# Queries bank by bank in twelve steps, first keys in four banks, and weights read during the values

### Which function is being tuned?

```python
xn = layernorm(x)
x  = x + gnn(xn, edges) + mix(xn)
x  = x + ffn(layernorm(x))          # int8 product

# mix: linear attention, 12 heads of 64
q, k, v = split(xn @ W_qkv + b_qkv)
qf, kf  = phi(q), phi(k)            # phi(t) = t + 1 if t > 0 else exp(t)
y = (qf @ (kf.T @ v)) / max(qf @ kf.sum(0), 1e-6)
mix = y @ W_out + b_out

# gnn: two graph-attention layers (4 heads, then 1)
xr = xn @ W[r]                      # for each edge type r
alpha = leaky_relu(xr[type, dst] @ q + xr[type, src] @ k, 0.2)
out[dst] += softmax_over_dst(alpha) * xr[type, src]
```

### Which lines change?

The queries are made one bank after another (eighteen matmuls to each), two banks to a step and twelve steps, each step with one count and three weight tiles; exponentials and outputs of a step are placed one step later in the programs of ScalarE and VectorE. The split weight tiles have six buffers in place of three. The first half of the keys uses four banks and four staging tiles in place of two, and the table sums are issued after the fifth product in place of the sixth. The reads of q, k, the biases and the first four weight tiles are issued ahead of the values' stores, and GpSimd splits q and k after the eighth value window.

```diff
-        ev_m = [place(f"ev_m{j}", [P, CW], F32, 169600 + 1536 * j) for j in range(2)]
+        ev_m = [place(f"ev_m{j}", [P, CW], F32, 166400 + 1536 * j) for j in range(4)]
...
-        wt = [place(f"wt{j}", [P, D], F32, (148480 if j < 3 else 76864) + 3072 * j) for j in range(6)]
-        wt_hi = [place(f"wt_hi{j}", [P, D], F16, 75776 + 1536 * j) for j in range(3)]
-        wt_lo = [place(f"wt_lo{j}", [P, D], F16, 80384 + 1536 * j) for j in range(3)]
-        qk = place("qk", [P, K6, 2, 2 * H], F16, 158016)
-        qk2 = place("qk2", [P, K6, 2, 2], F16, 158272)
+        wt = [place(f"wt{j}", [P, D], F32, (67584, 86080, 89152, 92224, 148480, 151552)[j]) for j in range(6)]
+        wt_hi = [place(f"wt_hi{j}", [P, D], F16, (75776 if j < 3 else 155376) + 1536 * j) for j in range(6)]
+        wt_lo = [place(f"wt_lo{j}", [P, D], F16, (80384 if j < 3 else 159984) + 1536 * j) for j in range(6)]
+        qk = place("qk", [P, K6, 2, 2 * H], F16, 95552)
+        qk2 = place("qk2", [P, K6, 2, 2], F16, 95744)
...
+            sp.wait_ge(ln_done, NB)
+            sp.dma_start(qkn[:, :, 0, :], q1.rearrange("(k p) h -> p k h", p=P), allow_slow_non_contiguous=True).then_inc(qk_ready, 16)
+            sp.dma_start(qkn[:, :, 1, :], k1.rearrange("(k p) h -> p k h", p=P), allow_slow_non_contiguous=True).then_inc(qk_ready, 16)
+            sp.dma_start(qkn2[:, :, 0:1], q2.rearrange("(k p) h -> p k h", p=P), allow_slow_non_contiguous=True).then_inc(qk_ready, 16)
+            sp.dma_start(qkn2[:, :, 1:2], k2.rearrange("(k p) h -> p k h", p=P), allow_slow_non_contiguous=True).then_inc(qk_ready, 16)
+
+            sp.dma_start(ocol[:, :], bo.rearrange("(p c) -> p c", c=K6)).then_inc(bias_in, 16)
+            sp.dma_start(o2col[:, :], b2.rearrange("(p c) -> p c", c=K6)).then_inc(bias_in, 16)
+            sp.dma_start(bcol[:, :], bf.rearrange("(p c) -> p c", c=K6)).then_inc(bias_in, 16)
+            for t in range(4):
+                wq_load(t)
...
-            with pool.Fori(0, W_Q) as w:
+            with pool.Fori(0, W_V + 8) as w:
...
+            def keys(n, bank, j):
+
+                act.activation(ev_m[j][:, :], ps[:, bank, 0:CW], ACT.Relu, scale=-1.0).then_inc(kv_m, 1)
+                act.wait_ge(kv_m, n + 1)
+                act.activation(ev_m[j][:, :], ev_m[j][:, :], ACT.Exp, scale=-1.0).then_inc(kv_e, 1)
+
+            for n in range(NB):
+                act.wait_ge(g_done, n + 1)
+                if n >= 4:
+                    act.wait_ge(kv_out, n - 1)
+                keys(n, 4 + n % 4, n % 4)
+            w_hi_part(2)
...
+                if t >= 6:
+                    act.wait_ge(wt_used, t - 5)
+                act.activation(wt_hi[t % 6][:, :], wt[t % 6][:, :], ACT.Copy, scale=SPLIT).then_inc(wt_hi_done, 1)
+
+            def exponential(n):
+
+                g, q = n % NRG, n // NRG
+                act.wait_ge(q_done, n + 1)
+                if n >= NRG:
+                    act.wait_ge(q_out, n - NRG + 1)
+                act.activation(q_m[g][:, :], ps[:, g, 0:RG], ACT.Relu, bias=nbq[:, q:q + 1], scale=-1.0).then_inc(q_mm, 1)
+                act.wait_ge(q_mm, n + 1)
+                act.activation(q_m[g][:, :], q_m[g][:, :], ACT.Exp, scale=-1.0).then_inc(q_ee, 1)
 
             act.wait_ge(bq_done, 1)
...
+            for h in range(NHQ):
+                if h >= 1:
+                    exponential(2 * h - 2)
+                    exponential(2 * h - 1)
+                    late_out(W_Q + h - 1)
+                for t in range(3 * h, 3 * h + 3):
+                    wt_high(t)
+                if h == NHQ // 2:
+                    w_hi_part(C_O)
+            for n in range(2 * NHQ - 2, 2 * NHQ):
+                exponential(n)
+            late_out(W_Q + NHQ - 1)
+            w_hi_part(C_O + 1)
+            act.wait_ge(wt_used, WT_TILES)
...
-            def query_block(q, more=True):
-
-                wa = W_Q + QW * q
-                for k in range(K6):
-                    wt_low(6 * q + k, k)
-                    if k == 2:
-                        count_part(wa + 1)
-                for g in range(NRG):
-                    n = q * NRG + g
-                    dve.wait_ge(q_ee, n + 1)
-                    dve.scalar_tensor_tensor(sub(QF, q)[:, g * RG:(g + 1) * RG], ps[:, g, 0:RG], sub(bq1, q), q_m[g][:, :],
-                                             ALU.add, ALU.max).then_inc(q_out, 1)
-                if more:
-                    count_part(wa + QW)
-
-            count_part(W_Q)
-            dve.wait_ge(ct_out[0], 16 * (3 * NB // 2 + 2) + 16)
-            dve.wait_ge(ct_out[1], 16 * (3 * NB // 2 + 1) + 16)
+                dve.scalar_tensor_tensor(wt_lo[k][:, :], wt[k][:, :], SPLIT, wt_hi[k][:, :], ALU.mult, ALU.subtract).then_inc(wt_lo_done, 1)
+
+            def query_out(n):
+
+                g, q = n % NRG, n // NRG
+                dve.wait_ge(q_ee, n + 1)
+                dve.scalar_tensor_tensor(QF[:, q, g * RG:(g + 1) * RG], ps[:, g, 0:RG], bq1[:, q:q + 1], q_m[g][:, :],
+                                         ALU.add, ALU.max).then_inc(q_out, 1)
+
             dve.wait_ge(bq_done, 1)
-            query_block(0)
-            w_lo_part(5)
-            with dve.Fori(1, K6 - 1) as q:
-                query_block(q)
-            query_block(K6 - 1, False)
+            for h in range(NHQ):
+                count_part(W_Q + h)
+                if h == 0:
+                    dve.wait_ge(ct_out[0], 16 * (3 * NB // 2 + 2) + 16)
+                    dve.wait_ge(ct_out[1], 16 * (3 * NB // 2 + 1) + 16)
+                if h >= 1:
+                    query_out(2 * h - 2)
+                    query_out(2 * h - 1)
+                for t in range(3 * h, 3 * h + 3):
+                    wt_low(t, t % 6)
+                if h == 1:
+                    w_lo_part(5)
+            for n in range(2 * NHQ - 2, 2 * NHQ):
+                query_out(n)
...
-                if i >= 2:
-                    pe.wait_ge(kv_out, i + 1)
-                product(0, xt_hi, xt_lo, i, 6 + i % 2, True).then_inc(g_done, 1)
+                if i >= 4:
+                    pe.wait_ge(kv_out, i - 1)
+                product(0, xt_hi, xt_lo, i, 4 + i % 4, True).then_inc(g_done, 1)
                 if i == 1:
                     table_rows()
-                if i == 5:
+                if i == 4:
...
             pe.wait_ge(ct_ev, W_S + 1)
-            for c in range(2):
-                cc = C_Q + c
-                pe.wait_ge(w_lo_done, cc + 1)
-                for fb in range(3):
-                    wa = W_Q + QW * (3 * c + fb)
-                    of_w = [window(pe, wa + u) for u in range(QW)]
-                    for k in range(K6):
-                        if k == 3:
-                            count_window(wa, 6, *of_w[0])
-                        t = 6 * (3 * c + fb) + k - 2
-                        if t == 0:
-                            pe.wait_ge(kvd_done, 2)
-                            pe.wait_ge(qk_ready, 70)
-                        if t >= 0:
-                            wq_tile(t)
-                        w_h, w_l = w_hi[cc % 2][:, k, fb * P:(fb + 1) * P], w_lo[cc % 2][:, k, fb * P:(fb + 1) * P]
-                        for step, (w, t) in enumerate(((w_h, xt_hi), (w_h, xt_lo), (w_l, xt_hi))):
-                            for g in range(NRG):
-                                n = (3 * c + fb) * NRG + g
-                                if k == 0 and step == 0 and n >= NRG:
-                                    pe.wait_ge(q_out, n - NRG + 1)
-                                last = pe.matmul(ps[:, g, 0:RG], w, t[:, k, g * RG:(g + 1) * RG], start=(k == 0 and step == 0),
-                                                 stop=(k == K6 - 1 and step == 2))
-                                if k == K6 - 1 and step == 2:
-                                    last.then_inc(q_done, 1)
-                    count_window(wa + QW - 1, 6, *of_w[QW - 1])
+            def query_part(n):
+
+                g, q = n % NRG, n // NRG
+                cc, fb = C_Q + q // 3, q % 3
+                if n % (3 * NRG) == 0:
+                    pe.wait_ge(w_lo_done, cc + 1)
+                if n >= NRG:
+                    pe.wait_ge(q_out, n - NRG + 1)
+                for k in range(K6):
+                    w_h, w_l = w_hi[cc % 2][:, k, fb * P:(fb + 1) * P], w_lo[cc % 2][:, k, fb * P:(fb + 1) * P]
+                    cols = slice(g * RG, (g + 1) * RG)
+                    pe.matmul(ps[:, g, 0:RG], w_h, xt_hi[:, k, cols], start=(k == 0), stop=False)
+                    pe.matmul(ps[:, g, 0:RG], w_h, xt_lo[:, k, cols], start=False, stop=False)
+                    last = pe.matmul(ps[:, g, 0:RG], w_l, xt_hi[:, k, cols], start=False, stop=(k == K6 - 1))
+                last.then_inc(q_done, 1)
+
+            for h in range(NHQ):
+                query_part(2 * h)
+                if h == 1:
+                    pe.wait_ge(kvd_done, 2)
+                    pe.wait_ge(qk_ready, 70)
+                if h >= 1:
+                    wq_tile(3 * h - 3)
```

(105 more changed lines are left out.)

### What did one profiled run look like?

How to read it: one execution, slowest core, us unless ns; L and a number is a source line. 1 busy time by engine, 2 the same in 40 slices (tenths; PEclk the granted TensorE clock), 3 DMA queues, 4 the chain that set the end, 5 groups by cost and what they waited for, 6 DMA issues and landing times.

```text
span 1705.8 us, 34908 instructions
## 1 busy us (share of the span) xinstructions
PE 1566.9 (92%) x10294; PEld 1112.6 (65%) x10295; DVE 1257.2 (74%) x2652; ACT 816.6 (48%) x1079; POOL 205.4 (12%) x473
## 2 busy tenths in 40 slices
PE   5699996786799999999999999989999999999987
PEld 3355564455655666689999999986555555555544
DVE  7378875775449999568899898974675477777785
ACT  6233322454124556278888888863222233343352
POOL 4011112210000000000000000000000133333340
PEclk9899997998799999999999999998999999999998
DMA  5112114440066665461004131232675531011112
GB/s 186 28 63 69 51 58 120 144 139 34 22 177 213 208 196 162 144 191 47 31 30 123 61 114 41 74 101 68 195 203 187 185 125 55 6 49 55 62 63 91
DMA packets 127716, 177.72 MB, mean 104 GB/s; under 512 B 15980, under 2 KB 99157, under 8 KB 127628
## 3 DMA queue, kind: packets, MB, share of 16 engines
q1 hardware_dynamic: 127628, 176.62, 32.9%
HBM read 119.69 MB, written 56.89 MB: 104 GB/s over the span
## 4 chain that ended last, share of the span: by engine, by line
PE 69%; issue 16%; DVE 8%; ACT 2%; DMA 2%; DVEq 1%; POOL 1%; POOLq 0%; SPq 0%; ACTq 0%
PE ps L2245 22%; PE ps L2199 14%; PE ps L2305 7%; PE ps L2304 7%; PE ps L2028 3%; PE ps L2011 2%; PE ps L2012 2%; PE ps L2013 2%; DVE oh_q L1531 1%; PE ps L2112 1%; PE ps L2316 1%; PE ps L2136 1%; DVE oh_p L1532 1%; PE ps L2182 1%; DMA tab_d<-tab 1%
## 5 line engine op out<-in xcount | busy, mean ns | idle before, releaser
L2245 PE MATMUL ps<-xrh,pf 128*128 (+1 forms) x2400 | 399.1, 329 | 4.8 <-DVE pf L1785 4.8
L2245 PEld LDWEIGHTS ps<-xrh,pf 128*128 128x128 f32 x2400 | 392.5, 190 | 11.4 <-issue 8.9
L2304 PE MATMUL ps<-x,ph 128*128 (+1 forms) x600 | 195.8, 326 | 12.5 <-POOL pl L1040 12.5
L2011 PE MATMUL ps<-w_hi,xt_hi 128*128 128x384 f16 x600 | 199.3, 332 | 3.3 <-DVE ev L1831 3.3
L1531 DVE TENSOR_SCALAR oh_q<-pat,cw 125x420 f16<-125x420 uint16 x450 | 145.0, 322 | 77.3 <-PE ps L2028 49.8
L2012 PE MATMUL ps<-w_lo,xt_hi 128*128 128x384 f16 x600 | 198.9, 332 | 0.0
L2013 PE MATMUL ps<-w_hi,xt_lo 128*128 128x384 f16 x600 | 198.6, 331 | 0.0
L1785 DVE SCALAR_TENSOR_TENSOR pf<-vb,CT 128x1260 f32<-128x1260 f32 x118 | 172.8, 1467 | 33.9 <-PE ps L2245 33.9
L2305 PE MATMUL ps<-x,ph 128*128 (+1 forms) x600 | 197.1, 329 | 0.0
L1781 DVE SCALAR_TENSOR_TENSOR vb<-vb,tb 128x1260 f32<-128x1260 f32 x118 | 170.0, 1466 | 12.8 <-ACT vb L1279 11.9
L1693 DVE CUSTOM_DVE_ANT_0 tt_junk<-kbc,mb 126x1260 bf16<-126x1260 f32 x120 | 169.1, 1466 | 12.0 <-issue 12.0
(11 more groups left out here) (279 smaller groups left out, 2416.1 us busy)
## 6 DMA issues: line engine op xcount, KB each, us to landing
qbc<-tq_d SPq DMA_DIRECT2D x12, 1260.0 KB, 6.7
wst<-in_L_gnn_W SPq DMA_DIRECT2D x60, 192.0 KB, 3.0
xr_d<-ev SPq DMA_DIRECT2D x60, 192.0 KB, 2.0
x_d<-ev SPq DMA_DIRECT2D x60, 192.0 KB, 2.4
mb_d<-mb SPq DMA_DIRECT2D x30, 310.1 KB
mb<-mb_d SPq DMA_DIRECT2D x30, 310.1 KB
xrh<-xr_d SPq DMA_DIRECT2D x3, 2880.0 KB, 15.5
x<-x_d SPq DMA_DIRECT2D x2, 3840.0 KB, 17.9
```

The lines of the kernel that those rows point to most:

```text
L2011: pe.matmul(ps[:, bank, 0:CW], a_hi, hi[:, k, :], start=(k == 0 and not bias), stop=False)
L2245: mm = pe.matmul(out[b], pf[j][:, b * DB:b * DB + P], x, start=(first and b % 2 == 0), stop=False, skip_group_check=True)
L2304: pe.matmul(ps[:, bank, 0:CW], p, cols(off, off + CW), start=start, stop=False, skip_group_check=True)
```

### How long did it take before?

| | before |
| --- | --- |
| median of 3 runs | 1705.0 us (1702.95 to 1705.88) |
| the profiled execution | 1707.47 us, span 1705.8 us |
| TensorE busy | 1566.9 us (92%) |
| VectorE busy | 1257.2 us (74%) |
| ScalarE busy | 816.6 us (48%) |
| chain that ended last | TensorE 69%, issue 16%, VectorE 8%, ScalarE 2% |

### Faster or slower?

Run time went down by 2.9%.

The changed kernel takes 1653.2 us (median of four runs, 1650.72 to 1659.72) against 1703.97 us before on the same chip: a ratio of 0.9707, 95% interval 0.9677 to 0.9736, or 50.8 us less. The profiled execution has a span of 1650.7 us against 1705.8.

A forecast was written before the change was run, and what follows sets the result against it. VectorE's own work was taken to bind the queries, twelve steps of 8.8 us. From 1705 us, 32 came off for the query stage and 3 for the keys, giving 1670; 2 given back for handshakes made 1672, range 1662 to 1687.

The forecast's parts named there:

- What bounds the queries: Query stage: VectorE's own work binds in each of twelve steps, 8.8 us; TensorE, with 8.0 us of work, waits a little.
- The length of a step: Query stage: 8.8 us a step, twelve steps 106 us, the stage 110 us in place of 142, 32 us less.
- The count: Query step, VectorE: a count put at 5.3 us, from the last exponential's end, over the rest of an output.
- three low tiles: Query step, VectorE: three low tiles at 0.78 us each, 2.4 us of the 8.8.
- two outputs: Query step, VectorE: two outputs at 0.56 us each, 1.1 us of the 8.8.
- The room for handshakes: New query steps: 2 us given back for handshakes, added to the sum of 1670 us.
- The finer handshakes: Query steps, slower side: handshakes between three engines make a step 10.1 us or longer; about 1710 us, chance of slower 0.03.
- The start: Query stage: VectorE begins when its key-value copies are done, at 268 to 270 us; 4 us allowed for this start.
- The keys: Keys: table sums issued one product earlier, 3 us less; four banks free TensorE from waiting for outputs.
- The weighted sums: After the query stage: the weighted sums lose two tiles off their chain, for a gain of 0.
- The other reason named for a slower kernel: Values, slower side: added reads hold up the stores of the counts; with finer handshakes about 1710 us, chance of slower 0.03.
- The delay of exponentials and outputs by a step: Query steps: each bank's exponential and output go behind the next count, against their running one behind another; no separate size.

### Why it was more than predicted

**The main cause.** 1672 us was forecast for the change and 1653.2 us measured, against 1704.0 us before. The query stage, from VectorE's first copy of the key-value sums to TensorE's first weighted sum, became 45.6 us shorter, out of 50.8 us in all, because VectorE, whose instructions run in program order, no longer stood still in it: its waits fell from 43.1 us (10.8 for the first codes, 13.7 for exponentials, 14.8 for room for one-hot rows, 3.8 of issue) to 0.5 us, and from the first count to the end it works in 93.09 of 93.30 us. The other 3.0 us of the 45.6 are time counted as VectorE's work: an output behind a wait takes 0.55 us, and the 24 of them 13.2, while a pair without a wait takes 0.92 us, and twelve pairs 11.0. With the third matmul of each group left out, TensorE had 13.2 us less to do and the stage stayed at 97.5 us to a tenth; so VectorE's own work is now the length of the stage.

**The clock had a part in it.** In the old stage TensorE stood idle again and again, and its granted clock was 0.90 in the mean; in the new one it is 1.00, and TensorE is busy for 94.0 us in place of 102.6 with the same matmuls. Three of VectorE's six waits for room fell behind matmuls at the lower level and took 3.85, 3.49 and 2.95 us, against 1.49 us each for the other three: 5.8 of the 14.8 us. The prediction read its step from a stretch at full clock and had no term for this. It is the new steps that ended these waits, not a better clock: with the reads alone moved early in the old kernel the clock was 0.95 and the waits were still 15.8 us, and with the reads late again in the new one it was 0.94 and VectorE had no wait for TensorE in the stage.

**What bounds the queries: right in the main.** The prediction said that in the old kernel the exponentials, outputs and the next count ran one behind another, and that in the new steps VectorE would bind and TensorE wait a little in each. VectorE binds, as the run with fewer matmuls shows. TensorE is busy 89.75 / 12 = 7.5 us of a step (8.0 was forecast), and waits for VectorE's one-hot rows six times only, 2.7 us in all.

**The length of a step: wrong, and this is what put the time outside the range.** The prediction took 8.8 us: 5.3 for a count, 2.4 for three low tiles, 1.1 for two outputs. Measured are 4.0, 2.6 and 0.9, 7.53 in all. The count was the mis-sized term. It was read in the chain of waits from the end of the last exponential to the next low tile, 324.65 to 330.30, 5.65 us, of which it put 5.3 down to the count. The timeline shows in that stretch an output of 0.55 us, 0.78 us of idle time, and a count only from 326.11 to 330.13: 4.0 us. So 1.3 us of old output and old gap went into each of twelve steps, 16 us in all, out of the 18.8 us by which 1672 was too high. Two smaller misses run against each other: three low tiles are 0.2 us longer than forecast, as 0.78 us was only the part of a tile that lay on the chain, and two outputs 0.2 us shorter. The sum also left out a piece of work: in the second step VectorE splits a chunk of weights for 2.55 us.

**The room for handshakes: not needed.** 2 us were given back for them; VectorE idles 0.2 us in twelve steps. The finer handshakes were also named as the way to a slower kernel, by steps of 10.1 us or more; a step is 7.53.

**The start: right.** VectorE was to begin when its key-value copies were done, 4 us after the start of the stage; its last copy ends at 259.7 and its first count begins at 260.2, 3.2 us after ScalarE's copy of the last value count, which is where the forecast counts from. By itself this is 11 us: with the reads alone moved early in the old kernel the stage is 11.1 us shorter (0.9925 of the time before, interval 0.9898 to 0.9951), and with the reads late again in the new one 10.7 us longer. The prediction had it inside one sum and gave it no size.

**The keys: right in direction, too small.** 3 us were forecast from table sums one product earlier. Over three traces with the old keys and five with the new, the DMA transfer that follows the sums (the table's way out to memory) starts 5.2 us sooner. Beyond the product, the waits for two banks are gone: in the old kernel TensorE waited 2.2 us for a key output near 40 us, behind VectorE's table copies, and the granted clock was then 0.50 from 42 to 46 us, against 1.00 in the changed kernel. With the old keys and the new queries the same wait came but the clock stayed at 1.00, and so it did with the old keys and the early reads, so the fall of the clock is not a sure part of the cost. How the 5 us split between the sums and the banks was not tried.

**The weighted sums: nothing seen, as forecast.** 0 was forecast for the two tiles that left them. From the first weighted sum to the first output product it is 56.9 us before and 54.9 after. But the same stretch is 54.5 us in the other run with the old order, and 51.5 to 58.7 us in the other five with the new one; an effect of the change is not seen within this spread.

**The reads during the values did no harm.** The other reason named for a slower kernel was that the added reads would hold up the stores of the counts. From the ninth key output to the first key-value copy it is 264.4 - 83.3 = 181.1 us before and 256.0 - 76.0 = 180.0 us after, with the reads inside.

**Which part of the steps does it.** The steps without the start are worth 34.5 us. With three tile buffers in place of six the stage is 7.3 us longer, so the room is about a fifth. The delay of exponentials and outputs by a step is worth nothing: with both in their own step the stage is 97.5 us again and the time 0.9699 of before. Here the prediction was wrong, as it named this order beside the banks and the room as what the change does against the waits. The other 27 us are left for banks that end two by two, for where count and tiles stand between them, and for the clock that no longer falls. These were not tried apart. Three buffers cost 10.4 us by the ratio of the medians and 7.3 us in the stage of the one trace, which is of the shortest of its four runs.

### What carries over to other kernels?

Before a stage's new length is summed, read each piece of work from the timeline of its engine, from its own first instruction to its last; a stretch between two rows of a chain can hold another instruction and an idle gap that the change removes. Where two in-order engines hand work to each other, list the waits and the busy time of both, with the granted clock beside them. Here the old stage minus VectorE's 43.1 us of waits is 100.0 us, within 3 us of what the change reached. But that sum would have done as a forecast only for one who knew that VectorE would bind: TensorE was busy for 102.6 us of the same stage at a clock of 0.90, and this fell to 94.0 us as the clock rose to 1.00. The Trainium skill, "Perfetto Trace Analysis", section "Optimization Strategies", advises to optimize the engines that block the critical path while the matmul engine idles; the traces agree, as the gain came from VectorE's order and GpSimd's early codes, with all matmuls kept.

### What was not expected?

- Two engines can both show 20.0 of 20 us busy while only one sets the pace. The run with fewer matmuls told them apart: 76.57 us of TensorE in place of 89.75, no change in the stage.
- The clock at the start of the keys differs from trace to trace: from 28 to 34 us, where the change has hardly begun, the granted clock was 0.83 in the kernel before and 0.50 in the changed one, but 0.86 in the changed one with three tile buffers. The same point of the program came up to 3.3 us earlier or later in traces with the same keys (49.4 to 52.7 us for one transfer), so a difference of that size is read from several traces.
